# Two of layer 1's four weight blocks in one VectorE pass, a later normalisation in the relation layer, and TensorE busy at first

**Profiler page.** One profiled execution on the slowest core, in us unless ns is written; L12 is line 12 of the kernel. 1 busy time (PEld: TensorE's weight loads), 2 busy tenths in 40 slices (PEclk: granted clock), 3 DMA queues, 4 the chain that ended last, 5 costly groups with the idle time before them and its releaser, 6 DMA issues. The chain is left out here.

```text
span 426.8 us, 9181 instructions
## 1 busy us (share of the span) xinstructions
PE 358.8 (84%) x2774; PEld 315.1 (74%) x2781; DVE 360.0 (84%) x1390; ACT 309.9 (73%) x832; POOL 294.3 (69%) x367
## 2 busy tenths in 40 slices
PE   2789999999979686887876899999999779999960
PEld 1589999999968686786776889989888654554540
DVE  0077999999999999999999988999899988787862
ACT  1478899999765757665867776877778466877764
POOL 3327898778776774756665768777777856888882
PEclk9999999999989999989999999999999999999995
DMA  5999873000000000000000000000000000012222
GB/s 153 220 248 249 186 138 69 0 2 2 2 1 2 1 2 1 2 0 2 2 1 2 1 2 2 3 0 2 2 1 2 2 0 1 33 68 75 75 74 78
DMA packets 8755, 18.19 MB, mean 43 GB/s; under 512 B 1280, under 2 KB 2560, under 8 KB 8704
## 3 DMA queue, kind: packets, MB, share of 16 engines
q0 software_dynamic: 2304, 8.39, 10.5%
q1 hardware_dynamic: 5280, 8.72, 5.9%
q10 hardware_dynamic: 1120, 0.46, 0.4%
HBM read 21.76 MB, written 4.19 MB: 61 GB/s over the span
## 5 line engine op out<-in xcount | busy, mean ns | idle before, releaser
L518 PE MATMUL o_ps<-h_scaled,PT 128*128 128x129 f32 (+1 forms) x1536 | 184.0, 279 | 3.5 <-DVE PT L986 2.7
L518 PEld LDWEIGHTS o_ps<-h_scaled,PT 128*128 128x128 f32 x1536 | 178.5, 195 | 5.6 <-DVE PT L986 2.8
L986 DVE SCALAR_TENSOR_TENSOR PT<-rows_ps,factors,MT 128x512 f32<-128x512 f32 x128 | 88.8, 737 | 0.4
L742 ACT ACTIVATE X<-y,rstd 128x128 f32<-128x128 f32 x192 | 60.9, 388 | 31.1 <-POOL rstd L293 31.1
L461 PE MATMUL h_ps<-wx,xT 128*128 128x130 f32 x384 | 53.9, 284 | 22.1 <-DVE smax L935 21.3
L293 POOL TENSOR_TENSOR rstd<-var_eps,neg_half 128x4 f32<-128x4 f32 x64 | 68.6, 1071 | 5.0
L461 PEld LDWEIGHTS h_ps<-wx,xT 128*128 128x128 f32 x384 | 48.2, 193 | 28.9 <-issue 28.7
L1059 DVE BATCH_NORM_STATS2 stats<-y 128x6 f32<-128x128 f32 x256 | 56.0, 281 | 6.7 <-DVE y L1039 0.5
L267 POOL TENSOR_TENSOR h_scaled<-hx,factors 128x516 f32<-128x516 f32 x32 | 35.1, 1097 | 18.5 <-ACT factors L692 8.9
L243 POOL TENSOR_TENSOR mean_term<-h_mean,empty_row 128x512 f32<-128x512 f32 x32 | 38.2, 1194 | 13.9 <-DVE residual L1039 13.9
L308 POOL TENSOR_TENSOR elu_exp<-elu_exp,X 128x512 f32<-128x512 f32 x32 | 40.8, 1275 | 7.7 <-ACT elu_exp L735 7.4
(11 more groups left out here) (117 smaller groups left out, 656.0 us busy)
## 6 DMA issues: line engine op xcount, KB each, us to landing
MT<-adj_by_j POOLq DMA_DIRECT2D x16, 512.0 KB, 9.3
X<-x SPq DMA_DIRECT2D x16, 256.0 KB, 5.9
out<-X SPq DMA_DIRECT2D x16, 256.0 KB, 2.0
w_rel<-w SPq DMA_DIRECT2D x1, 256.0 KB, 3.0
w_back<-w_by_output ACTq DMA_DIRECT2D x1, 192.0 KB, 3.3
wx<-w_by_input ACTq DMA_DIRECT2D x1, 192.0 KB, 5.6
bias<-b ACTq DMA_DIRECT2D x1, 64.0 KB, 4.5
bias<-b SPq DMA_DIRECT2D x1, 64.0 KB, 7.9
```

Of the source, the lines that this page charges most:

```text
L518: last = pe.matmul(o_ps[it.b][:, ic, first:1 + D], PT[:, it.b, jc, ic * P:(ic + 1) * P], h_scaled[:, it.b, jc, first:1 + D], start=(jc == ...
L742: last = act.activation(X[:, it.g, c, :], y[:, it.b, c, :], ACT.Copy, scale=rstd[:, it.b, c:c + 1])
L986: dve.scalar_tensor_tensor(out=PT[:, it.b, c, :], in0=rows_ps[:], scalar=factors[:, it.b, 1, c:c + 1], in1=m, op0=ALU.max, op1=ALU.mult, * ...
```

**Old kernel.**

| What | us |
|---|---|
| median of 3 runs | 428.8 (428.34 to 429.11) |
| the profiled execution's own time | 428.55 |
| its span in the trace | 426.8 |
| busy in the span: TensorE, VectorE | 358.8, 360.0 |
| busy in the span: ScalarE, GpSimd | 309.9, 294.3 |
| VectorE busy in 130 to 200 (layer 1) | 67.94 of 70 |
| first projection of a graph, 8 matmuls, at 12.05 | 1.94 |
| a later one at 25.56 | 1.13 |
| last TensorE work before 415, then VectorE, GpSimd, ScalarE and the store | 12 |

**Computes.**

```python
# layer 1
h = x @ W; s1 = h @ a1; s2 = h @ a2
e = leaky_relu(s1[:, :, None] + s2[:, None, :], 0.2)
att = softmax(where(adj > 0, e, -9e15), axis=1)
x = layernorm(x + elu(att @ h))
...
# relation layer
masks = relation[None] == rel_ids[:, None, None, None]
y = sum_r (masks[r] @ x) @ weight[r]
x = layernorm(x + y + bias)
```

**Patch.** One constant moves one more block of layer 1 to the way through GpSimd and ScalarE. In the relation layer the normalisation by ScalarE comes a slot later; y and the small tiles of the normalisation have three buffers there, and the list of slots is one longer. Before the weights land, TensorE transposes the identity 12 times into a PSUM tile that is not in use yet.

```diff
-FIRST, ALL_STEPS = -4, 2 + G * (LAYERS + 1)
+FIRST, ALL_STEPS = -4, 3 + G * (LAYERS + 1)
...
-WHOLE = 1
+WARM_UP = 12
+WHOLE = 2
 EDGES = C - WHOLE
...
+        self.t = (g + 2) % 3 if l == LAYERS else self.b
...
-        y = sb("y", [P, 2, C, D])
+        y = sb("y", [P, 3, C, D])
...
-        mean_var = sb("mean_var", [P, 2, C, 2])
-        var_eps = sb("var_eps", [P, 2, C])
-        rstd = sb("rstd", [P, 2, C])
-        neg_mean = sb("neg_mean", [P, 2, C])
-        offset = sb("offset", [P, 2, C])
+        mean_var = sb("mean_var", [P, 3, C, 2])
+        var_eps = sb("var_eps", [P, 3, C])
+        rstd = sb("rstd", [P, 3, C])
+        neg_mean = sb("neg_mean", [P, 3, C])
+        offset = sb("offset", [P, 3, C])
...
         @block.tensor
         def _(pe):
+            pe.wait_ge(sem("ident"), 1)
+            for k in range(WARM_UP):
+                pe.transpose(o_ps[0][:, k % C, 0:P], ident[:], ident[:])
             pe.wait_ge(sem("w_in"), W_IN)
...
-            pe.wait_ge(sem("ident"), 1)
...
-                if at(-2):
-                    it = at(-2)
-                    take_norm(it)
+                if at(-3):
+                    take_norm(at(-3))
...
-                elif it.l > 0 or it.g >= 2:
+                elif it.l == LAYERS:
+
+                    dve.wait_ge(sem("x_new"), it.done - 3)
+                elif it.g >= 2:
 
                     dve.wait_ge(sem("x_new"), it.done - 2)
```

More of the change, by code:

```diff
@@ L289, in find_rstd @@
                 pool.wait_ge(sem("mean_var"), it.done)
-                pool.tensor_tensor(var_eps[:, it.b, :], mean_var[:, it.b, :, 1], eps_tile[:], ALU.add)\
+                pool.tensor_tensor(var_eps[:, it.t, :], mean_var[:, it.t, :, 1], eps_tile[:], ALU.add)\
                     .then_inc(sem("var_eps"), 1)
                 pool.wait_ge(sem("var_eps"), it.done)
-                pool.tensor_tensor(rstd[:, it.b, :], var_eps[:, it.b, :], neg_half[:], ALU.pow)\
+                pool.tensor_tensor(rstd[:, it.t, :], var_eps[:, it.t, :], neg_half[:], ALU.pow)\
                     .then_inc(sem("rstd"), 1)
             def find_offset(it):
-                pool.tensor_tensor(neg_mean[:, it.b, :], mean_var[:, it.b, :, 0], minus_one[:], ALU.mult)\
+                pool.tensor_tensor(neg_mean[:, it.t, :], mean_var[:, it.t, :, 0], minus_one[:], ALU.mult)\
                     .then_inc(sem("neg_mean"), 1)
@@ L301, in find_offset @@
                 pool.wait_ge(sem("neg_mean"), it.of_layer)
-                pool.tensor_tensor(offset[:, it.b, :], neg_mean[:, it.b, :], rstd[:, it.b, :], ALU.mult)\
+                pool.tensor_tensor(offset[:, it.t, :], neg_mean[:, it.t, :], rstd[:, it.t, :], ALU.mult)\
                     .then_inc(sem("offset"), 1)
@@ L747, in take_norm @@
                 for c in range(C):
-                    last = act.activation(X[:, it.g, c, :], y[:, it.b, c, :], ACT.Identity,
-                                          bias=offset[:, it.b, c:c + 1], scale=rstd[:, it.b, c:c + 1])
+                    last = act.activation(X[:, it.g, c, :], y[:, it.t, c, :], ACT.Identity,
+                                          bias=offset[:, it.t, c:c + 1], scale=rstd[:, it.t, c:c + 1])
                 last.then_inc(sem("x_new"), 1)
@@ L1044, in take_out @@
                     dve.wait_ge(sem("residual"), it.of_layer + G)
-                    dve.tensor_tensor(y[:, it.b, :, :], o[:, :, 1:1 + D], residual[:, it.b, :, :],
+                    dve.tensor_tensor(y[:, it.t, :, :], o[:, :, 1:1 + D], residual[:, it.b, :, :],
                                       ALU.add).then_inc(sem("y_sum"), 1)
@@ L1072, in finish @@
                     dve.wait_ge(sem("mean_var"), it.done - 1)
-                moments(it.b, sem("y_sum"), sem("stats"), it.done)
+                moments(it.t, sem("y_sum"), sem("stats"), it.done)
             def aggregate(it):
-                mean_and_variance(it.b, sem("stats"), it.done, "mean_var")
+                mean_and_variance(it.t, sem("stats"), it.done, "mean_var")
             def attention_slot(at, n):
```

**After the run.** The kernel now needs 2.6% more time.

The changed kernel took 441.23 us (median of 10 runs, 440.65 to 443.53); the kernel before, run beside it, 429.41. One run of the kernel before took 603.73 us; it counts as slow and is not in the ratio. The ratio is 1.026 with an interval of 1.0217 to 1.0303: slower by some 12 us. The profiled execution took 441.43 us, its span is 439.3, which is 12.5 more than before.

The account below looks back on a forecast made before the run. A ring of GpSimd, ScalarE and VectorE was taken to bound layer 1, TensorE to limit the relation layer's gain: 428.8 + 17 - 4 + 1 - 1 = 441.8, rounded to 441.5 us; range 435 to 446.

Parts of the forecast that it names:

- a ring through three engines in layer 1: Layer 1: GpSimd, ScalarE and VectorE wait in a circle of some 7.1 us; the second block adds 1.2 us a slot, about +17.
- the relation layer: Normalisation one slot later: -4 us, limited to 6% of some 65 us by TensorE's busy time; +1 at the end.
- the start: Busy identity transposes before the weights land: first projections a little faster, -1 us, if the effect outlasts the weight wait.
- 0.55 us of slack: Layer 1: gap from the hinge's end (169.65) to VectorE's column weight (170.20), the only slack seen.
- thirteen full slots: Layer 1: thirteen slots each 1.2 us longer, +15.5 us in all.
- 2 at the entry: Layer 1: the slots at its entry add another 2 us.
- VectorE's saved pass: Layer 1: VectorE loses one of three edge passes, 0.68 us a slot, which becomes a wait at the column weight.
- the rival forecast: Layer 1: GpSimd and ScalarE have enough slack, VectorE's pass counts in full, 414 us; faster by over 0.2%: chance 0.10.
- the tail: End of the kernel: ScalarE has one more normalisation of 1.65 us queued ahead of the last, +1 us.

**Why the prediction was right.**

The time was forecast at 441.5 us and is 441.23: twelve microseconds slower, by the mechanism that was named, a ring through three engines in layer 1. That the total fits to 0.3 us is in part luck, for parts of the sum were off and made up for one another: the relation layer gave 4.1 us where 3 was forecast, the start 0.8 where 1 was, and 0.4 us that the sum did not have were lost behind layer 1.

**The main cause: a ring through three engines in layer 1.** The forecast said that GpSimd (mask multiplication, ELU sum, rstd), ScalarE (scaling of X, fill, hinge) and VectorE (column weight, reciprocal) hold one another in a ring of some 7.1 us, inside a slot (the time from one graph to the next) of 7.61, and that a second mask multiplication (1.12) and a second fill (0.62) less 0.55 us of slack make each slot 1.2 us longer. Measured: 8.77 us, +1.16. Over layer 1, from the first scaling of h to the last, +17.0 us; +17 was forecast. The split of these 17 us was another: nine of the fifteen distances between scalings grew by 1.14 to 1.17 us, 10.4 together, and the other six, by -0.24 to 2.20, gave 6.6, where the forecast had thirteen full slots with 15.5 and 2 at the entry. With one block as a whole again and all else as changed, the kernel took 423.83 us and this stretch 117.0 us; with the second fill left out it took 432.92 us, at 8.16 us a slot; with ScalarE's or GpSimd's order alone changed, so that fills, or second mask multiplication and ELU sum, left the ring, the kernel took 432.91 and 429.41 us for the same work, 441.23 being the time of the change. TensorE's granted clock, lower in layer 1 after the change (0.90 and 0.83 in two stretches, before 0.98 and 1.00), doesn't explain the loss: with the second fill left out it was 0.90 from 130 to 200 too, and the slot shorter by that fill.

**Where VectorE's saved pass went: half wrong.** The forecast let the saved 0.68 us a slot become waiting for the hinge at the column weight, which with the 1.2 us makes 1.9 us. That wait was only 0.80 us in a typical slot (11.8 us over twelve waits). Another 0.96 went into the subtraction of the maximum, four elements per partition: 0.22 us before (median of 16) and 1.18 in that slot after (median 1.08), where it ends with GpSimd's ELU sum. In the changed kernel this costs nothing, since VectorE waits for the hinge behind it. But when the ring was opened by moving rstd ahead on GpSimd, an instruction of the same size took 1.21 us, ending with GpSimd's second mask multiplication, in a slot of 7.93 us, and that kernel took 429.41 us beside 428.7 for the one before. So the rival forecast, VectorE's pass counting in full (414 us), had a second obstacle that wasn't foreseen.

What GpSimd does meanwhile matters. In the kernel before, the same subtraction lies inside GpSimd's rstd, also 128x4, in ten of sixteen slots, and takes 0.22 us there:

```profile
166.61 1.02 POOL L293 TENSOR_TENSOR rstd<-var_eps,neg_half 128x4 f32<-128x4 f32 x1
...
166.99 0.22 DVE L942 TENSOR_SCALAR col_tmp<-hx,smax 128x4 f32<-128x4 f32 x1
```

The second block moved it, in most slots, to a place beside GpSimd's 128x512 work.

The Trainium skill, "SBUF — State Buffer", section "Who interferes with whom", says that VectorE and GpSimd share one pair of ports, that on VectorE's side `tensor_scalar` in a two-port mode contends for it, and an instruction with two SBUF inputs where GpSimd's reads SBUF, and that the loser blocks for the whole instruction. The ends that coincide here (VectorE's at 171.75, GpSimd's at 171.72) agree with it; the subtraction that is over at 167.21, inside an rstd that lasts until 167.63, does not. No run took the port away by itself, so the port as the reason stays argued.

**The relation layer: the step that was mis-sized.** There the normalisation by ScalarE comes a slot later, with three buffers. Forecast: -4 us in its steady part, with TensorE's idle 6% as the limit of the gain, and +1 at the end, because ScalarE has one more normalisation queued. Measured: -2.0 and -2.1, -4.1 together where -3 was forecast; the limit was taken for the size, and the sign of the tail was wrong. GpSimd's groups in the relation layer (total busy us, mean ns of one, idle before and what ended it), before:

```profile
L357 POOL TENSOR_TENSOR residual<-X,bias 128x512 f32<-128x512 f32 x10 | 12.7, 1274 | 2.9 <-DVE y L1045 2.9
L293 POOL TENSOR_TENSOR rstd<-var_eps,neg_half 128x4 f32<-128x4 f32 x10 | 11.1, 1111 | 0.8
...
L290 POOL TENSOR_TENSOR var_eps<-mean_var,eps_tile 128x4 f32<-128x4 f32 x9 | 1.8, 203 | 1.8 <-DVE mean_var L1066 1.5
```

and after:

```profile
L359 POOL TENSOR_TENSOR residual<-X,bias 128x512 f32<-128x512 f32 x11 | 14.0, 1271 | 0.5 <-DVE y L1051 0.3 <-issue 0.2
L295 POOL TENSOR_TENSOR rstd<-var_eps,neg_half 128x4 f32<-128x4 f32 x10 | 13.1, 1306 | 0.8
L292 POOL TENSOR_TENSOR var_eps<-mean_var,eps_tile 128x4 f32<-128x4 f32 x10 | 6.0, 598 | 0.2 <-DVE mean_var L1072 0.2
```

GpSimd's waits for VectorE's sums fell from 2.9 us to 0.3, but its 128x4 sum for rstd grew from 0.20 to 0.60 us and rstd from 1.11 to 1.31; the negated mean, stretched before, fell from 0.46 to 0.24. One slot of the changed kernel, on VectorE and GpSimd, shows how:

```profile
410.45 1.27 POOL L359 TENSOR_TENSOR residual<-X,bias 128x512 f32<-128x512 f32 x1
...
411.26 1.01 DVE L1131 TENSOR_TENSOR split<-rest,split 128x512 bf16<-128x512 f32 x1
411.68 0.65 POOL L292 TENSOR_TENSOR var_eps<-mean_var,eps_tile 128x4 f32<-128x4 f32 x1
...
412.41 1.34 POOL L295 TENSOR_TENSOR rstd<-var_eps,neg_half 128x4 f32<-128x4 f32 x1
```

VectorE's difference (L1131), with two inputs in SBUF, starts beside GpSimd's residual (until 411.72) and takes 1.01 us instead of 0.69 (medians of after and before); GpSimd's sum (411.68 to 412.33) ends with that difference (412.27). GpSimd so has work nearly all the time (18.23 of 20 us from 380 to 400), and its slot is 3.77 us (residual at 410.45, the next at 414.22); before it was 3.92 (382.73 to 386.65). TensorE is busy 19.27 of 20 us in this layer, too; which of the two would hold it first was not told apart.

At the end the third buffer did what the forecast left out; this is read from the two timelines, and no run had the buffer alone. Timeline before: VectorE's sum waits for the normalisation of two graphs earlier, which frees its y:

```profile
412.48 1.65 ACT L748 ACTIVATE X<-y,offset,rstd 128x128 f32<-128x128 f32 x4 [0.88 <-POOL offset L302]
...
414.21 0.69 DVE L1045 TENSOR_TENSOR y<-o_ps,residual 128x512 f32<-128x512 f32 x1 [0.84 <-issue]
...
417.21 0.69 DVE L1045 TENSOR_TENSOR y<-o_ps,residual 128x512 f32<-128x512 f32 x1 [0.84 <-issue]
```

The normalisation runs from 412.48 to 414.13, the sum starts at 414.21, and 3.0 us later the same again (normalisation until 417.12, sum at 417.21). Timeline after:

```profile
426.85 0.69 DVE L1051 TENSOR_TENSOR y<-o_ps,residual 128x512 f32<-128x512 f32 x1 [0.92 <-PE o_ps L577]
...
429.25 0.69 DVE L1051 TENSOR_TENSOR y<-o_ps,residual 128x512 f32<-128x512 f32 x1 [0.26 <-issue]
...
430.51 5.15 ACT L752 ACTIVATE X<-y,offset,rstd 128x128 f32<-128x128 f32 x12 [1.34 <-POOL offset L304]
...
433.77 0.20 POOL L304 TENSOR_TENSOR offset<-neg_mean,rstd 128x4 f32<-128x4 f32 x1
```

The sums follow one another after 2.4 us, and ScalarE's queue of three normalisations is no burden: a third of 5.15 us each, the last starts near 433.9, when its offset (433.77 + 0.20) has just come.

**The start: the gain came, but little of it the way that was said.** For the twelve transposes before the weights land, -1 us was forecast, from a faster first projection. That projection still took 1.94 us, at 11.98; TensorE was idle from 4.35 to 7.29 us after its work on the identity. The transposes that follow at 15.8 took 0.66 us instead of 0.95, and VectorE's first weight pass came 0.35 us earlier (21.52 to 21.17). Up to layer 1 the lead was 0.8 us; the transposes weren't tested alone.

**What to carry to other kernels.**

An engine that is 97% busy isn't proof that taking work from it shortens the slot: follow the order of the instructions once around through all engines back to the same instruction, add the times from each start to the next, and compare with the slot. Busy time can also hide waiting, as the small instruction of 1.18 us shows. If the ring has less slack than the work that is moved into it, the move costs the difference, however idle the engines look that take it. And the same work in another order can be worth as much as work saved: ahead of a chain that others wait for, put only what the chain needs.

**What the runs showed of the hardware that was not expected.**

A VectorE instruction on 128x4 elements that otherwise takes 0.22 us took 1.18 to 1.25 us when it started at nearly the same time as a GpSimd mask multiplication or ELU sum (128x512, 1.16 to 1.29 us), and it ended within 0.03 us of that. Inside GpSimd's rstd (128x4, 1.02 us) it took 0.22 us, so not every GpSimd instruction does this. The same happens the other way round (GpSimd's 0.20 us became 0.65 beside a VectorE difference of 128x512). The records show this as a longer instruction, not as a wait, so a view of waits doesn't list it.

TensorE's granted clock in layer 1 went from 0.98 and 1.00 to 0.95 and 0.89 in the kernel with one block as a whole again, with the layer's length the same to 0.3 us. A lower clock was no loss there, where VectorE and the ring, not TensorE, set the slot.
